# The last batch's inner norms on ScalarE's root and VectorE's reciprocal, and the first batch's projections placed earlier in the front

## The chip, the cores and the metric

One core of a Trainium2 chip runs the whole program. The metric is the device time of one execution in microseconds (us), as the median of several runs; a second number, the span, is what the hardware profiler saw between the first and the last instruction of one profiled execution. The engines are TensorE (PE; its weight loads, PEld, overlap its matmuls), VectorE (DVE), ScalarE (ACT), GpSimd (POOL) and SyncE, whose queue (SPq) issues the DMAs.

## The reference, cut to what matters

16 images are cut into 196 patches each, embedded, and joined with 512 text tokens: 708 tokens of 64 values for each batch. Then

```python
h = concatenate([tok(x), txt], axis=1)
h = h + attn(layernorm(h))              # a linear attention over all tokens
h = h + ffn(layernorm(h))               # four heads, four experts, causal softmax
```

and in the second block, for each of four heads of D = 16 values,

```python
q, k, v = ...                            # sx @ wq, wk, wv, with 4 query experts per head
att = softmax(q k^T * 4 + causal)        # 708 x 708 for each head and expert
mixed = sum_e softmax(gate)_e * (att_e v)
hn = (y - mean(y)) / sqrt(var(y) + 1e-8) * ln_g + ln_b        # y = mixed + resid : norm "y"
hx = fc2(relu(fc1(hn)))
fout = (z - mean(z)) / sqrt(var(z) + 1e-8) * fnorm_g + fnorm_b  # z = hx + hn : norm "z"
out = fout * softmax(fout @ fgate_w.T)
```

The two inner norms, y and z, are over 16 values each: 24 groups (4 heads by 6 token tiles) on each of 128 partitions.

## The kernel before, in words

Every engine has one program written out by hand; semaphores tie them together. Each engine runs its instructions in the order of the program, so an instruction that waits holds up all that stands behind it on its engine.

**The front.** The first block (patch embedding and linear attention) works on pairs of batches in a loop over `step` from -2 to 8. In one step three pairs are at different points: `tk = step + 2` is embedded, `nx = step + 1` is normalised, `mid = step` gets its K, V and Q products, `back = step - 1` is finished. The last instruction for a pair is GpSimd's `H <- H + TMP` (L650), which counts up `h2_done`. TensorE's order in a step is: six transposes of XN (L1391), the Gram products of `back` (L1403, L1406), K (L1417), V (L1421), transposes (L1426), Q (L1435), then the place (step, 0), embedding of `tk` (L1357), the product `t2` of `back` (L1446), the product `q4s` of `mid` (L1454), then the place (step, 1).

**The loop.** The second block has iterations `it` of 88 slots. In iteration `it`, part C does the scores and exponentials of batch `it`, part M the row maxima of batch `it + 1`, part A the norm, the transposes and the Q/K projections of batch `it + 2`, part D1 all that follows the attention of batch `it - 1` (gates, norm y, feed-forward, norm z, final gate, output). Iterations -1 to 16 run one after another once `h2_done` has reached 8. Iteration 16 holds D1 of batch 15 alone, with nothing else to run beside it.

**The early pieces.** Part A of batch 0 would be iteration -2. It is cut at given slots into nine pieces, and each piece is run by every engine at a place (step, half) of the front. Place (step, 0) lies after Q on TensorE, after the copy of KVW (L809) on ScalarE, after KV1 (L1109) on VectorE and before L650 on GpSimd; place (step, 1) is the end of the step on each engine, on GpSimd behind L650. The cuts are slots 0, 5, 10, 12, 17, 20, 31, 41, 65 and 88. In them: norm of the batch (slots 2 to 10), two transposes to XFT (16 and 19, L1244, copied out by ScalarE at L706), the residual product (20, L1292, copied at L709), and six projections (L1304) at slots 22, 31, 38, 45, 65 and 74, numbered 0 to 5 here: 0 and 1 make K, 2 and 3 the first half of Q, 4 and 5 the second. Each projection goes through TensorE, ScalarE's copy out (L718, same slot) and cast to bfloat16 (L730, one slot on), VectorE's remainder (L934, two slots on) and GpSimd's second and third part (L572 and L574, eight slots on), which counts up `q3`. All projections share one PSUM bank, so each waits until ScalarE has copied out the one before.

**SyncE's part.** When `q3` has reached 4, SyncE issues the DMAs that spread the parts of K and of the first half of Q over partitions: six of 177 KB (L453) and six of 44 KB (L456). At `q3` = 6 follows the same for the second half. TensorE's first maxima of the loop (L1191, iteration -1) wait until the first twelve have landed.

**The inner norms** (`inner_norm` on VectorE, y at slot 35 and z at slot 63 of D1): the sum (L875), the centring (L878), ScalarE's square (L748), the reduction to the variance (L881); then GpSimd scales and adds 1e-8 (L599) and raises to the power -0.5 (L602); then VectorE multiplies (L884), applies the gain (L887) and the bias (L890). After z come a transpose (L1250), its copy by ScalarE (L759), the gate product (L1346), three small instructions of VectorE (L991 to L997) and ScalarE's exponential (L762).

Of the kernel before, what the change touches and what calls it, by code (L numbers as in the profile page):

```python
# [19 lines left out]
P = 128  # L20
# [168 lines left out]
def build(nc, a, out):  # L189
    ctx = ExitStack()  # L190
    with ctx:
        signals = {}

        def S(name):

            if name not in signals:
                signals[name] = ctx.enter_context(nc.semaphore(name))
            return signals[name]

        def sb(name, shape, dt=F32, stack=ctx):  # L200
            return stack.enter_context(nc.sbuf_tensor(name, shape, dt))
# [17 lines left out]
        F2R = sb("F2R", [3, 2, E])  # L219
        F2S = sb("F2S", [3, E], BF16)  # L220
        ONES = sb("ONES", [3, P], BF16)
        SEL = part3("sel").rearrange("p (n c) -> p n c", n=HEADS)
        R = sb("R", [P, HEADS, TILES, D])
        GB = part3("gb").rearrange("p (n e) -> p n e", n=HEADS)
# [81 lines left out]
        def it_static(it):  # L306
            return it if isinstance(it, int) else None
# [18 lines left out]
        def early_slots():  # L326

            cuts = (0, A_AT[3] - 1, A_AT[5], TURN_AT[0] - 4, TURN_AT[0] + 1, TURN_AT[1] + 1, PROJ_AT[1], PROJ_AT[2] + 3, PROJ_AT[4], SLOTS)
            places = ((3, 1), (4, 1), (5, 1), (6, 0), (6, 1), (7, 0), (7, 1), (8, 0), (8, 1))
            return {place: cuts[n:n + 2] for n, place in enumerate(places)}  # L330

        def early(eng, iteration, step, half):
# [9 lines left out]
        def done(eng, step, times):  # L342

            group, steps = STEPS[step]
            eng.wait_ge(S(group), (times - 1) * len(steps) + steps.index(step) + 1)
# [148 lines left out]
        def _(pool):  # L494
# [17 lines left out]
            def iteration(it, p, C, M, A, D1, prev_a, first, slots=range(SLOTS)):  # L512
# [24 lines left out]
                for slot in slots:  # L537
# [39 lines left out]
                    if D1:  # L577
# [15 lines left out]
                                                   W4[:, k6, :].rearrange("p k (e o) -> p k e o", o=1).broadcast_to((P, TILES, EXPERTS, D)),  # L593
                                                   ALU.mult).then_inc(S("mixed"), 1)
                        for name, at, v in (("y", Y_AT + 4, 6), ("z", Z_AT + 4, 12)):
                            if slot == at:
                                done(pool, f"{name}_var", b + 1)
                                apart(pool)
                                pool.tensor_scalar(S1[:, v, :], S1[:, v - 1, :], 1.0 / D, INNER_EPS, ALU.mult, ALU.add  # L599
                                                   ).then_inc(S(f"{name}_eps"), 1)  # L600
                                pool.wait_ge(S(f"{name}_eps"), b + 1)
                                pool.tensor_tensor(S1[:, v + 1, :], S1[:, v, :], NEG_HALF, ALU.pow).then_inc(S(f"{name}_rstd"), 1)  # L602
# [55 lines left out]
        def _(act):  # L658
            def iteration(it, p, C, M, A, D1, prev_a, first, slots=range(SLOTS)):
# [25 lines left out]
                for slot in slots:  # L685
# [54 lines left out]
                    if D1:  # L740
                        b = it - 1
                        if slot == DEN_AT + 5:
                            done(act, "gate_sub", b + 1)
                            act.activation(EG, LG, ACT.Exp).then_inc(S("gate_exp"), 1)
                        for name, at in (("y", Y_AT + 2), ("z", Z_AT + 2)):
                            if slot == at:
                                done(act, f"{name}_centred", b + 1)
                                act.activation(AS[:, :, :].rearrange("p t (n d) -> p (t n) d", n=HEADS), YC[:, :, :], ACT.Square  # L748
                                               ).then_inc(S(f"{name}_squared"), 1)
# [85 lines left out]
        def _(dve):  # L835
# [5 lines left out]
            def iteration(it, p, C, M, A, D1, prev_a, first, slots=range(SLOTS)):  # L841
# [27 lines left out]
                def inner_norm(name, b, slot, at, src, v, gain, bias, dst):  # L869
# [10 lines left out]
                        dve.wait_ge(S(f"{name}_squared"), b + 1)  # L880
                        stage(dve.reduce_sum(S1[:, v - 1, :], AS[:, :, :].rearrange("p t (n d) -> p (t n) d", n=HEADS), AX.X), f"{name}_var")  # L881
                    if slot == at + NORM_LAG:
                        dve.wait_ge(S(f"{name}_rstd"), b + 1)
                        stage(dve.tensor_tensor(YC[:, :, :], YC[:, :, :], s1(v + 1), ALU.mult), f"{name}_norm")  # L884
                    if slot == at + NORM_LAG + 1:
                        done(dve, f"{name}_norm", b + 1)
# [148 lines left out]
            def main_weights():  # L1035
# [2 lines left out]
                dve.tensor_copy(IDB[:, :], IDENT).then_inc(S("w_main"), 1)  # L1038
                dve.tensor_copy(MASKB[:, :], part2("mask")).then_inc(S("w_main"), 1)
                dve.wait_ge(S("w3_in"), 16)  # L1040
                dve.memset(ONES[:, :], 1.0).then_inc(S("bias_parts"), 1)
                dve.tensor_copy(F2P[:, 0, :], F2B).then_inc(S("bias_parts"), 1)
                dve.wait_ge(S("bias_parts"), 2)
# [445 lines left out]
```

## Time and profile before

| | |
|---|---|
| time, median of 3 runs | 1475.87 us (1475.08 to 1475.94) |
| the profiled execution's own time | 1478.75 us |
| its span | 1476.9 us |
| TensorE / VectorE / ScalarE / GpSimd busy | 90% / 82% / 63% / 51% of the span |
| mean granted TensorE clock | 0.970 of full speed |
| GpSimd's power -0.5 on 24 columns (L602) | 32 times, 136.9 us in all |
| ScalarE's table loads | 3 |

In the rows of a timeline the columns are: start in us, duration in us, engine, line of the kernel, operation, written tile <- read tiles with shapes, and the count of merged instructions; in brackets how long the engine had been idle before it and what ended that. PEclk 1.00 is the full clock of TensorE (2.4 GHz), 0.50 half of it (1.2 GHz). A row of the view by source line gives the shortest, median and longest duration in ns.

### The profile page before, as it was taken

To read this page: it belongs to the slowest core of one execution; us is meant where nothing else is said; L and a number is where in the kernel's file an instruction comes from. 1 tells how busy PE (TensorE), PEld (TensorE's weight loads), DVE (VectorE), ACT (ScalarE), POOL (GpSimd) and SP (SyncE) were. 2 spreads that over 40 slices of the span, in tenths; PEclk is the share of its full clock that TensorE was granted. 3 is DMA by queue.
4 is the path that set the end of the run, shared out by engine and by line. 5 is a ranking of instruction groups with operands and counts; after the bars stand their busy time and mean duration, and the time that the engine had idled before them with its cause. 6 is when DMAs were issued, how large, how long until landed. Compare 5 with 4: busy or idle time off the path is not lost.

```text
span 1476.9 us, 32155 instructions
## 1 busy us (share of the span) xinstructions
PE 1330.8 (90%) x12106; PEld 787.7 (53%) x12170; DVE 1206.0 (82%) x2375; ACT 925.6 (63%) x2023; POOL 748.0 (51%) x968
## 2 busy tenths in 40 slices
PE   5998579999999999999999999999999999999761
PEld 4886335555555555555555555555545555555331
DVE  6774598788989898989898998989898989888333
ACT  2544137766766677767676767676667767666740
POOL 4543224355555646565645465556565555543542
PEclk8999799999999999999999999999999999999985
DMA  6200651503333333333333333241414233330000
GB/s 237 94 34 2 78 68 21 65 12 45 44 39 49 40 49 39 49 39 49 40 49 39 50 37 51 28 56 21 58 20 56 27 51 37 40 49 2 7 6 5
DMA packets 59634, 65.85 MB, mean 45 GB/s; under 512 B 20312, under 2 KB 58200, under 8 KB 58456
## 3 DMA queue, kind: packets, MB, share of 16 engines
q1 hardware_dynamic: 59048, 62.59, 28.7%
q8 instruction: 97, 1.59, 0.5%
q10 hardware_dynamic: 432, 1.20, 0.2%
q14 instruction: 57, 0.47, 0.1%
HBM read 13.38 MB, written 2.90 MB: 11 GB/s over the span
## 4 chain that ended last, share of the span: by engine, by line
PE 65%; DVE 20%; ACT 6%; issue 4%; POOL 3%; DMA 1%; SPq 0%; POOLq 0%; ACTq 0%; DVEq 0%
PE PS L1214 16%; PE PS L1176 14%; PE PS L1191 12%; DVE NM L852 10%; PE PS L1226 4%; ACT PT L669 3%; PE PS L1194 3%; POOL S L602 2%; PE PS L1304 2%; PE PS L1312 2%; DVE NP L852 1%; PE PS L1357 1%; DVE S L875 1%; DVE YC L878 1%; PE PS L1334 1%
## 5 line engine op out<-in xcount | busy, mean ns | idle before, releaser
L669 ACT ACTIVATE PT<-PS 128x392 f32<-128x392 f32 (+3 forms) x1408 | 685.6, 522 | 239.0 <-PE PS L1176 230.3
L852 DVE TENSOR_REDUCE NM<-PS 128x1 f32<-128x452 f32 (+4 forms) x1216 | 677.9, 587 | 88.2 <-PE PS L1194 48.6
L1191 PE MATMUL PS<-KA,QA 125*128 125x452 bf16 (+5 forms) x2048 | 488.0, 290 | 42.4 <-DVE NM L852 16.1
L1176 PE MATMUL PS<-QA,KA 128*128 128x392 bf16 (+3 forms) x1344 | 459.4, 344 | 38.8 <-ACT PT L669 38.1
L519 POOL TENSOR_SCALAR_AFFINE_SELECT PT<-PT 128x512 f32<-128x512 f32 (+1 forms) x384 | 252.8, 668 | 254.8 <-ACT PT L669 251.8
L1214 PE MATMUL PS<-PT,VA 128*32 128x196 f32 (+4 forms) x5120 | 304.9, 365 | 0.6 <-POOL PT L519 0.6
L1191 PEld LDWEIGHTS PS<-KA,QA 125*128 125x128 bf16 (+1 forms) x2048 | 187.2, 100 | 158.1 <-DVE NM L852 61.3
L1176 PEld LDWEIGHTS PS<-QA,KA 128*128 128x128 bf16 (+1 forms) x1408 | 142.6, 102 | 216.4 <-ACT PT L669 120.5
L1194 PE MATMUL PS<-MASKB,IDB 128*128 128x128 bf16 (+3 forms) x896 | 226.0, 252 | 0.0
L1214 PEld LDWEIGHTS PS<-PT,VA 128*32 128x32 f32 x5120 | 137.1, 109 | 148.1 <-issue 118.9
L602 POOL TENSOR_TENSOR S<-S,NEG_HALF 128x24 f32<-128x24 f32 x32 | 136.9, 4279 | 2.7
L852 DVE TENSOR_REDUCE NP<-PS 128x2 f32<-128x392 f32 (+1 forms) x192 | 112.6, 601 | 30.7 <-PE PS L1194 29.2
L1226 PEld LDWEIGHTS PS<-W3S,OT 128*128 128x128 f32 x768 | 104.8, 193 | 11.7 <-ACT FXT L759 3.3
L1194 PEld LDWEIGHTS PS<-MASKB,IDB 128*128 128x128 bf16 (+1 forms) x896 | 89.2, 100 | 28.3 <-issue 0.6
L1226 PE MATMUL PS<-W3S,OT 128*128 128x84 f32 x768 | 102.7, 270 | 1.2 <-DVE OT L866 1.1
L591 POOL TENSOR_TENSOR MIXP<-RAW,S 128x384 f32<-128x384 f32 x64 | 53.9, 899 | 56.4 <-DVE S L968 56.4
L718 ACT COPY QR<-PS 128x354 f32<-128x354 f32 x96 | 43.6, 454 | 59.2 <-PE PS L1304 59.2
L866 DVE TENSOR_TENSOR OT<-PS,MT 128x708 f32<-128x708 f32 x64 | 57.1, 892 | 16.5 <-PE PS L1214 12.6
L574 POOL TENSOR_TENSOR Q<-QR,Q 128x354 bf16<-128x354 f32 x64 | 63.0, 985 | 5.3
L572 POOL TENSOR_SCALAR Q<-QR 128x354 bf16<-128x354 f32 x64 | 38.1, 595 | 42.6 <-DVE QR L934 40.2
L599 POOL TENSOR_SCALAR S<-S 128x24 f32<-128x24 f32 x32 | 7.0, 219 | 94.1 <-DVE S L881 94.1
L678 ACT COPY RAW<-PS 128x504 f32<-128x504 f32 x64 | 37.1, 580 | 25.6 <-PE PS L1226 25.1
(204 smaller groups left out, 1454.8 us busy)
## 6 DMA issues: line engine op xcount, KB each, us to landing
QA<-Q SPq DMA_DIRECT2D x192, 177.0 KB, 6.4
X<-in_x SPq DMA_DIRECT2D x8, 1176.0 KB, 7.0
KA<-K SPq DMA_DIRECT2D x128, 44.2 KB, 6.8
KA<-K2B SPq DMA_DIRECT2D x64, 44.2 KB, 6.9
MT<-MK SPq DMA_DIRECT2D x64, 44.2 KB, 4.4
out<-OUT SPq DMA_DIRECT2D x16, 160.0 KB
H<-in_txt SPq DMA_DIRECT2D x8, 256.0 KB, 7.5
QA<-NT SPq DMA_DIRECT2D x32, 33.2 KB
```

What stands on the lines that cost most here:

```text
L519: pool.affine_select(out=PT[j][0:r, :, 0:r], in_=PT[j][0:r, :, 0:r], pattern=[[0, EXPERTS], [1, r]], compare_op=ALU.is_ge, fill=0.0, base= ...
L574: pool.tensor_tensor(low, src, mid, ALU.subtract).then_inc(S("q3"), 1)
L591: pool.tensor_tensor(MIXP[:, k6, :, :].rearrange("p k d e -> p k e d"), RAW[:, n, :, 0:RAWC].rearrange("p t (e c) -> p t e c", e=EXPERTS)[ ...
L602: pool.tensor_tensor(S1[:, v + 1, :], S1[:, v, :], NEG_HALF, ALU.pow).then_inc(S(f"{name}_rstd"), 1)
L669: act.activation(PT[j][0:r, e0:e0 + ne, lo - j * P:lo - j * P + w], PS[0:r, ring_bank(S_BANKS, p, slot), 0:ne * w].rearrange("p (e w) -> p ...
L852: dve.tensor_reduce(dst, PS[0:r, ring_bank(M_BANKS, 1 - p, slot), 0:ne * w].rearrange("p (e w) -> p e w", e=ne), AX.X, ALU.max, negate=Tru ...
L866: stage(dve.tensor_tensor(OT[:, 0:SEQ], PS[:, PV_BANK:PV_BANK + 2, :].rearrange("p a w -> p (a w)")[:, 0:SEQ], MT[q][:, n, :], ALU.mult), ...
L1176: pe.matmul(PS[0:r, ring_bank(S_BANKS, p, slot), 0:ne * w], KA[p][:, n, j * P:j * P + r], QA[p][:, h0:h0 + ne, lo:lo + w], start=True, sto ...
L1191: mm = pe.matmul(bank[:, e * w:(e + 1) * w], QA[q][0:P - MROWS, n * EXPERTS + e0 + e, s0:s0 + r], KA[q][0:P - MROWS, n, lo:lo + w], start= ...
L1194: mm = pe.matmul(bank.rearrange("p (e w) -> p e w", e=ne)[:, :, w - r:w], IDB[:, 0:r], MASKB[:, 0:r].rearrange("p (e w) -> p e w", e=1).br ...
L1214: mm = pe.matmul(PS[32 * e:32 * e + 32, PV_BANK + bank, at:at + hi - lo], VA[q][0:r, j, n, :], PT[j][0:r, e, lo - j * P:hi - j * P], start ...
L1226: mm = pe.matmul(side(TILES * SELC)[:, t * SELC:(t + 1) * SELC], OT[:, t * P:(t + 1) * P], SEL[:, n, :], start=True, stop=True)
```

## The change

Two edits. First, in the last batch alone (`it_static(b) == BATCH - 1`, so in iteration 16), GpSimd's two instructions of each inner norm are left out; ScalarE takes the square root of variance / 16 + 1e-8 with the epsilon as a bias tile, and VectorE takes the reciprocal and waits for it before the multiplication. One slot after the gates' exponential, ScalarE takes a root of a spare tile whose result nobody reads. The epsilon tile is filled by VectorE in the front. Second, the places of the nine pieces are moved: the first three by a whole step, the others by half a step.

```diff
             cuts = (0, A_AT[3] - 1, A_AT[5], TURN_AT[0] - 4, TURN_AT[0] + 1, TURN_AT[1] + 1, PROJ_AT[1], PROJ_AT[2] + 3, PROJ_AT[4], SLOTS)
-            places = ((3, 1), (4, 1), (5, 1), (6, 0), (6, 1), (7, 0), (7, 1), (8, 0), (8, 1))
+            places = ((2, 1), (3, 1), (4, 1), (5, 1), (6, 0), (6, 1), (7, 0), (7, 1), (8, 0))
...
                         for name, at, v in (("y", Y_AT + 4, 6), ("z", Z_AT + 4, 12)):
-                            if slot == at:
+                            if slot == at and it_static(b) != BATCH - 1:
                                 done(pool, f"{name}_var", b + 1)
...
+                        if slot == DEN_AT + 6 and it_static(b) == BATCH - 1:
+                            act.wait_ge(S("inner_eps"), 1)
+                            act.activation(SPARE[:, 0:1], EPSI[:, 0:1], ACT.Sqrt)
+                        for name, at, v in (("y", Y_AT + 4, 6), ("z", Z_AT + 4, 12)):
+                            if slot == at and it_static(b) == BATCH - 1:
+                                done(act, f"{name}_var", b + 1)
+                                act.activation(S1[:, v, :], S1[:, v - 1, :], ACT.Sqrt, bias=EPSI[:, 0:1], scale=1.0 / D
+                                               ).then_inc(S("last_std"), 1)
...
                     if slot == at + NORM_LAG:
-                        dve.wait_ge(S(f"{name}_rstd"), b + 1)
+                        if it_static(b) == BATCH - 1:
+                            dve.wait_ge(S("last_std"), 1 if name == "y" else 2)
+                            dve.reciprocal(S1[:, v + 1, :], S1[:, v, :]).then_inc(S("last_rstd"), 1)
+                            dve.wait_ge(S("last_rstd"), 1 if name == "y" else 2)
+                        else:
+                            dve.wait_ge(S(f"{name}_rstd"), b + 1)
                         stage(dve.tensor_tensor(YC[:, :, :], YC[:, :, :], s1(v + 1), ALU.mult), f"{name}_norm")
...
                 dve.wait_ge(S("w3_in"), 16)
+                dve.memset(EPSI[:, :], INNER_EPS).then_inc(S("inner_eps"), 1)
                 dve.memset(ONES[:, :], 1.0).then_inc(S("bias_parts"), 1)
```

The projections by place, before and after:

| piece (slots) | what is in it for TensorE | before | after |
|---|---|---|---|
| 12 to 16 | transpose 1 | (6, 0) | (5, 1) |
| 17 to 19 | transpose 2 | (6, 1) | (6, 0) |
| 20 to 30 | residual product, projection 0 | (7, 0) | (6, 1) |
| 31 to 40 | projections 1, 2 | (7, 1) | (7, 0) |
| 41 to 64 | projection 3 (and GpSimd's parts of 2 and 3) | (8, 0) | (7, 1) |
| 65 to 87 | projections 4, 5 | (8, 1) | (8, 0) |

## Rows read from the trace of the kernel before

**Rows 1.** Windows: length; PE, PEld, DVE, ACT, POOL busy; PEclk; DMA; GB/s

```profile
118.00:131.00 13.00, 11.28 (x82) 9.71 (x80) 3.66 (x9) 6.02 (x15) 1.35 (x3) 1.00 0.01 2
131.00:140.00 9.00, 8.46 (x40) 6.91 (x40) 5.63 (x12) 1.96 (x5) 5.15 (x6) 0.62 0.00 0
...
150.00:160.00 10.00, 0.00 (x0) 0.00 (x0) 0.00 (x0) 0.00 (x0) 1.45 (x3) 0.50 1.11 126
...
300.00:600.00 300.00, 287.30 (x2730) 165.82 (x2747) 270.15 (x536) 209.12 (x459) 170.38 (x222) 1.00 0.29 38
...
1428.00:1477.00 49.00, 9.17 (x33) 6.46 (x33) 15.45 (x32) 3.67 (x8) 14.73 (x11) 0.52 0.02 6
```

**Rows 2.** Timeline, from the fourth q3 to the first maxima of the loop

```profile
144.72 0.49 POOL L572 TENSOR_SCALAR Q<-QR 128x354 bf16<-128x354 f32 x1 [4.82 <-DVE QR L934]
...
145.30 0.85 POOL L574 TENSOR_TENSOR Q<-QR,Q 128x354 bf16<-128x354 f32 x1
...
146.18 3.92 SPq L453 DMA_DIRECT2D QA<-Q  x6
...
153.96 3.84 SPq L453 DMA_DIRECT2D QA<-Q  x6
...
160.37 0.42 PE L1191 MATMUL PS<-KA,QA 125*68 125x68 bf16 x4 [13.74 <-DMA KA<-K]
```

**Rows 3.** Timeline, the end of step 7 and step 8 of the front

```profile
130.97 1.50 PE L1454 MATMUL PS<-KVW,Q4T 128*128 128x2 f32 x12 [1.40 <-ACT Q4T L817]
...
134.25 1.80 POOL L650 TENSOR_TENSOR H<-H,TMP 128x768 f32<-128x768 f32 x1 [2.79 <-issue]
...
137.23 1.00 POOL L574 TENSOR_TENSOR K<-QR,K2B 64x354 bf16<-64x354 f32 x1
...
146.44 2.02 POOL L650 TENSOR_TENSOR H<-H,TMP 128x768 f32<-128x768 f32 x1 [0.29 <-DVE TMP L1138]
```

**Rows 4.** Timeline, steps 6 to 7 of the front

```profile
117.50 0.82 PE L1391 MATMUL PS<-IDENT,XN 128*128 128x128 f32 x6
...
125.78 1.27 PE L1292 MATMUL PS<-W3S,XFT 65*128 65x16 f32 x10
...
127.08 0.24 ACT L709 COPY R<-PS 128x96 f32<-128x96 f32 x1 [1.24 <-PE PS L1292]
127.37 0.86 PE L1304 MATMUL PS<-XFT,WK 128*128 128x354 f32 x2 [0.33 <-ACT R L709]
...
128.27 0.46 ACT L718 COPY QR<-PS 128x354 f32<-128x354 f32 x1 [0.95 <-PE PS L1304]
```

**Rows 5.** Timeline of the last iteration: norms y and z, final gate

```profile
1443.27 0.52 ACT L748 ACTIVATE AS<-YC 128x384 f32<-128x384 f32 x1 [7.88 <-DVE YC L878]
...
1449.08 0.56 DVE L884 TENSOR_TENSOR YC<-YC,S 128x384 f32<-128x384 f32 x1 [4.70 <-POOL S L602]
...
1460.43 0.56 DVE L881 TENSOR_REDUCE S<-AS 128x24 f32<-128x384 f32 x1 [0.59 <-ACT AS L748]
...
1465.68 0.56 DVE L884 TENSOR_TENSOR YC<-YC,S 128x384 f32<-128x384 f32 x1 [4.69 <-POOL S L602]
...
1468.44 0.48 ACT L759 COPY FXT<-PS 128x384 f32<-128x384 f32 x1 [8.04 <-PE PS L1250]
...
1471.17 0.22 ACT L762 ACTIVATE S<-S 128x24 f32<-128x24 f32 x1 [2.25 <-DVE S L997]
```

**Rows 6.** Front's table load; source lines: duration min/median/max ns, first and last start

```profile
17.84 1.28 ACT L799 ACT_TABLE_LOAD   x1
17.85 0.95 DVE L1084 TENSOR_REDUCE ST<-SQ 128x12 f32<-128x768 f32 x1 [0.91 <-ACT SQ L781]
...
L799 ACT ACTIVATE ST<-ST,EPS x8: 292/293/303, 19.1 to 110.4; 128x12 f32<-128x12 f32 x8
...
L964 DVE RECIPROCAL S<-S x16: 285/290/297, 308.9 to 1435.8; 128x24 f32<-128x24 f32 x16
...
L1068 DVE MEMSET WV<- x1: 62/62/62, 21.8 to 21.8; 1x4 f32 x1
```

More of the change, by code:

```diff
@@ L221, in build @@
         ONES = sb("ONES", [3, P], BF16)
+        EPSI = sb("EPSI", [P, 1])
+        SPARE = sb("SPARE", [P, 1])
         SEL = part3("sel").rearrange("p (n c) -> p n c", n=HEADS)
```

## The prediction, made before the changed kernel ran

> **What bounds the kernel now.** I read the views in this order. First the windows by stage [rows 1]: in the loop (one stretch of 300 us stands for it) TensorE is busy 287 of 300 us at the full clock, so nothing at its two ends is hidden by it and nothing there can slow it; but before it lie 10 us in which TensorE, VectorE and ScalarE do nothing at all and the DMA engines are full, and after it 49 us in which TensorE is busy 9 us and all engines together 49: a chain with one instruction at a time. The change touches just these two ends. Then the timeline from the last work of the front to the first of the loop [rows 2]: GpSimd finishes the fourth third part at 146.15 (145.30 + 0.85), SyncE's queue begins at 146.18, and TensorE's first maxima start at 160.37, released by the last DMA of the first twelve after 13.74 us of idling. Hence the entry into the loop is the time of `q3` = 4 plus 14.2 us. Last the timeline of the last iteration [rows 5]: between the variance and the multiplication VectorE stands idle 4.70 us for y and 4.69 for z, both ended by GpSimd's power.
>
> **The change part by part: the tail.** The variance of z ends at 1460.43 + 0.56 = 1460.99, the multiplication starts at 1465.68: 4.69 us; in y VectorE idles 4.70 between the same two instructions [rows 5]. In their place stand one root on ScalarE and one reciprocal on VectorE. The root with scale and bias tile on 12 columns takes 0.293 us [rows 6]; 24 columns are taken as 0.30. The reciprocal on 24 columns takes 0.29 [rows 6]. For the three hand-overs (VectorE to ScalarE, back, and the wait for its own reciprocal) I take 0.03 each, from the gap between SyncE's start and GpSimd's end at 146.15 [rows 2]. New length 0.30 + 0.29 + 0.09 = 0.68. Saved: 4.0 in each norm, 8.0 in all. Bounds of one norm: 0.59 without any gap, and 1.0 with gaps of 0.13; the tail gives 7.4 to 8.2. GpSimd's left-out instructions had nobody else waiting; what is late next is the same chain, as nothing runs beside it.
>
> **Table loads.** ScalarE must change its function table to the root's and back to the exponential's. A load lasts 1.28 us. The front's load started at 17.84, the moment ScalarE was free, while the variance that its root waited for ended only at 18.80 (17.85 + 0.95): the load runs ahead of the wait, and hides under it [rows 6]. The first new load belongs to the spare root and stands right behind the gates' exponential, and before the square of y ScalarE idles 7.88 us [rows 5]: hidden. The second stands ahead of the last exponential: ScalarE ends its copy at 1468.92 and the exponential starts at 1471.17 after 2.25 us of idling [rows 5]; 1.28 fits with 0.97 to spare. So I cost both at nothing; without cover they cost 2.6 us. The row shows 1.28 us for a switch, and the root behind it started at once. The Trainium skill, "ScalarE: Activation LUTs", section "What ACT_TABLE_LOAD costs", puts a switch at about 2.66 us with a drain; by that figure, as an estimate, the last switch would outlast its cover by 0.4 us, and the sum would be 0.4 us smaller.
>
> **The front.** The epsilon tile is one more memset of VectorE in a stretch in which GpSimd's first XN waits for VectorE: 0.06 us (bounds 0 and 0.2) lost [rows 6].
>
> The pieces up to transpose 2 move TensorE work of a few tenths between steps of the front; the sum of it stays. From there I follow the chain. After `q4s` of step 6 TensorE now does the residual product (1.27 us for ten of its twelve matmuls), waits 0.33 for ScalarE's copy of it and does projection 0 (0.86, the last tenths of which overlap with what follows). That is 2.3 us, taken without the overlap, so the transposes of step 7 start 2.3 us later than 117.50 [rows 4]. At (7, 0), where these stood, now stand projections 1 and 2. Projection 2 must wait for ScalarE's copy of 1 (0.46 [rows 4]) and each of them keeps ScalarE for its copy and for a cast that I take as long, so ScalarE's squares behind them end 1.4 us later than before and VectorE's TMP, behind two remainders, a mask and K2N, 1.1 us later. GpSimd's L650 of step 7 runs from 135.35 to 137.15 instead of from 134.25 [rows 3]. Now comes the gain. Projection 3 stands in (7, 1), behind a `q4s` that starts 1.4 us later than 130.97 [rows 3]: it is through TensorE at 134.8 (1.0 us taken, between 0.6 and 1.4, as the clock was 0.62 there [rows 1]), copied and cast by 135.8, its remainder taken by 136.4, or by 137.5 when it collides with L650. GpSimd needs for projection 2 and then 3 after L650 twice 0.49 + 0.85 [rows 2] with small gaps: 137.15 + 2.8 = 139.95, or 140.3 with the third part at 1.00 as in [rows 3]. I take 140.05. So GpSimd, behind L650, is what is late next, not TensorE. `q3` = 4 moves from 146.15 to 140.05: 6.1 us.
>
> SyncE's queue has nothing else to do then, and the DMA engines are idle up to 146, so the 14.2 us behind it stay: TensorE's maxima would start at 154.25. Two more conditions must hold by then. The second twelve DMAs began at 153.96 right behind the first [rows 2]; now their turn comes at 147.9. Projections 4 and 5 in (8, 0) leave TensorE at 143.2 by the same walk (step 8 starts some 0.8 us earlier, as projection 2 no longer stands in front of it), and GpSimd ends both at 146.3: in time. And the loop needs `h2_done` = 8. That was at 148.46 (146.44 + 2.02) [rows 3]. GpSimd's two projections now stand ahead of it, and `t2` stands behind two projections on TensorE; both put it at about 148.5 again: 5.7 us of room. The bounds of the front's gain: 4.5, if contention on GpSimd and VectorE costs 0.5 at each of three places, and 7.2, if L650 of step 7 comes at its old time.
>
> **Sum.** 8.0 + 6.1 - 0.1 = 14.0 us, made against the profiled span of 1476.9 us (its own time 1478.75, so 1.85 lie around the span, untouched, and it is 2.9 above the median). Against the median: 1475.87 - 14.0 = 1461.9 us, 0.95% less. With the bounds (11.8 to 15.4) 1460.5 to 1464.1. A change of this kernel under 0.2% (3 us) can't be told from none.
>
> **The rivals.** (A) The tail gains, the front only in part or not at all: the entry into the loop is held by `h2_done` or by `q3` = 4 all the same, because of queues on GpSimd and ScalarE that I have underrated. For it: after (7, 1) four GpSimd instructions stand in a row behind L650, and every projection stands between ScalarE instructions of the pairs. Against it: `h2_done` would have to be 5.7 us late to decide. It gives 1475.87 - 8.0 = 1467.9 with no gain of the front, 1465 with half of it. (B) The table loads are not hidden, or one of the functions between (the square, the relu, the copies) makes ScalarE load again within the norms: each such load puts 1.28 us, less its cover, on the path. Against it: in the front one load served roots, squares and copies [rows 6]. With two loads exposed: 1464.5. (C) Slower than before: TensorE's clock. After TensorE had idled 1.40 us ahead of 130.97, the stretch 131 to 140 got 0.62 of full speed on average, so 0.50 in most of it [rows 1, 3]. Now (6, 1) and (7, 0) are cut by waits for ScalarE. If the clock stays at 0.50 through steps 6 to 8, each us of TensorE's work there costs another; the stretch 118 to 131 holds 11.3 us of it [rows 1], steps 6 and 7 together so some 23, and from 14 us of it at half clock on, the change gains nothing, and 17 us would make it slower by 0.2%: 1479 to 1485. Against it: the same kind of gap, 0.33 us at 127.37, came while the clock was 1.00 [rows 1, 4], and work of the front that runs late does not move `q3` = 4 beyond what it itself is late. (D) The front gains more than I count (L650 of step 7 is not later, the casts run without contention): 1460.
>
> **How the numbers follow.** The forecast, both ends gaining as worked out, 0.72, at 1461.9 (1460.5 to 1464.1). A 0.13, split between 1465 and 1468. B 0.07. C 0.03. D 0.05. The range takes in the forecast, D, B and the nearer half of A: 1459.3 to 1466.0; outside are the far half of A, C, and a little on either side, about 0.15. Faster by over 0.2%: all but C and a remainder, 0.96; within 0.2% 0.02; slower 0.02.
>
> **What would show it.** In the tail: each gap between L881 and L884 near 0.7 us, a table load right behind the gates' exponential, another right behind the copy L759, ending about 0.9 us before the exponential, and no further one. In the front: transposes of step 7 near 119.8, L650 of step 7 near 135.4, the first L453 near 140.1, the first L1191 near 154.2, the second group of DMAs directly behind the first, and from there on every stage the same length as before. The prediction is wrong if L1191 is held by something other than DMA, if a second load stands in a norm, or if the loop itself changes length.

## The result, and the profile after

| | kernel before | changed kernel |
|---|---|---|
| median, us | 1476.26 (6 runs) | 1468.95 (6 runs, 1465.51 to 1470.39) |
| ratio | | 0.9946 [0.9932, 0.9961] |
| profiled execution, us (its span) | 1478.75 (1476.9) | 1465.51 (1463.3) |

The kernel became faster by 7.3 us of medians, about half of the 14.0 forecast, and 1468.95 lies above the range. The profiled spans differ by 13.6 us, so this one pair of traces would have called the forecast right. It takes the stages and the repeats to see where 7 us went.

The tail first, in the timeline of the changed kernel's last iteration (start, duration, engine, instruction; in brackets the idle time ahead of it and what ended it). It answers to [rows 5].

```profile
1429.85 1.28 ACT L749 ACT_TABLE_LOAD   x1
...
1438.28 0.55 DVE L891 TENSOR_REDUCE S<-AS 128x24 f32<-128x384 f32 x1 [0.59 <-ACT AS L758]
1438.87 0.31 ACT L753 ACTIVATE S<-S,EPSI 128x24 f32<-128x24 f32 x1 [0.62 <-DVE S L891]
1439.21 0.30 DVE L895 RECIPROCAL S<-S 128x24 f32<-128x24 f32 x1 [0.38 <-ACT S L753]
1439.55 0.56 DVE L899 TENSOR_TENSOR YC<-YC,S 128x384 f32<-128x384 f32 x1
...
1450.91 0.55 DVE L891 TENSOR_REDUCE S<-AS 128x24 f32<-128x384 f32 x1 [0.59 <-ACT AS L758]
...
1452.18 0.56 DVE L899 TENSOR_TENSOR YC<-YC,S 128x384 f32<-128x384 f32 x1
...
1455.44 1.28 ACT L772 ACT_TABLE_LOAD   x1
...
1457.67 0.22 ACT L772 ACTIVATE S<-S 128x24 f32<-128x24 f32 x1 [0.95 <-DVE S L1012]
```

Read the gap between the end of L891 and the start of L899: 1438.83 to 1439.55 in y and 1451.46 to 1452.18 in z, 0.72 us each where 4.70 and 4.69 stood. Both table loads lie under other work, the second ending 0.95 us before its exponential. That is the forecast step by step.

The front, in the windows (length, busy us of TensorE, its weight loads, VectorE, ScalarE, GpSimd; granted clock; DMA share; GB/s), answering to [rows 1]:

```profile
118.00:131.00 13.00, 12.31 (x74) 9.97 (x73) 2.83 (x8) 4.53 (x13) 2.42 (x3) 0.87 0.00 1
131.00:140.00 9.00, 7.41 (x42) 6.50 (x43) 7.13 (x13) 4.23 (x9) 3.06 (x3) 0.81 0.01 2
150.00:160.00 10.00, 2.51 (x16) 2.18 (x17) 1.72 (x4) 0.00 (x0) 1.13 (x1) 0.50 1.11 125
300.00:600.00 300.00, 287.48 (x2738) 166.61 (x2756) 270.23 (x538) 210.05 (x462) 172.51 (x226) 1.00 0.30 40
...
119.00:123.00 4.00, 3.67 (x17) 2.96 (x17) 0.79 (x2) 1.80 (x5) 0.14 (x2) 0.57 0.00 0
```

The timeline of the changed front, answering to [rows 2 to 4]:

```profile
116.41 1.50 PE L1470 MATMUL PS<-KVW,Q4T 128*128 128x2 f32 x12 [0.99 <-ACT Q4T L827]
...
119.59 1.55 PE L1320 MATMUL PS<-XFT,WK 128*128 128x354 f32 x2 [0.33 <-ACT R L711]
120.93 1.49 PE L1407 MATMUL PS<-IDENT,XN 128*128 128x128 f32 x6
...
129.88 0.76 PE L1320 MATMUL PS<-XFT,WK 128*128 128x354 f32 x2
...
133.01 0.85 POOL L576 TENSOR_TENSOR K<-QR,K2B 64x354 bf16<-64x354 f32 x1
133.09 1.15 DVE L949 TENSOR_TENSOR QR<-QR,Q 128x354 f32<-128x354 f32 x1 [0.51 <-ACT Q L732]
...
134.79 1.50 PE L1470 MATMUL PS<-KVW,Q4T 128*128 128x2 f32 x12 [1.40 <-ACT Q4T L827]
136.15 1.44 PE L1320 MATMUL PS<-XFT,WQ 128*128 128x354 f32 x2
138.33 1.81 POOL L652 TENSOR_TENSOR H<-H,TMP 128x768 f32<-128x768 f32 x1 [4.47 <-issue]
138.63 1.90 DVE L949 TENSOR_TENSOR QR<-QR,Q 128x354 f32<-128x354 f32 x1 [0.43 <-ACT Q L732]
...
140.11 0.77 POOL L574 TENSOR_SCALAR Q<-QR 128x354 bf16<-128x354 f32 x1
140.96 0.86 POOL L576 TENSOR_TENSOR Q<-QR,Q 128x354 bf16<-128x354 f32 x1
...
142.36 0.86 POOL L576 TENSOR_TENSOR Q<-QR,Q 128x354 bf16<-128x354 f32 x1
143.25 3.92 SPq L455 DMA_DIRECT2D QA<-Q  x6
...
149.32 1.80 POOL L652 TENSOR_TENSOR H<-H,TMP 128x768 f32<-128x768 f32 x1
...
151.03 3.84 SPq L455 DMA_DIRECT2D QA<-Q  x6
...
157.49 0.42 PE L1207 MATMUL PS<-KA,QA 125*68 125x68 bf16 x4 [10.69 <-DMA KA<-K]
```

What to see: the end of the chain is as foreseen. GpSimd finishes the fourth third part at 143.22, SyncE's queue starts at 143.25, and the first maxima start 14.24 us later, released by a DMA. But `q3` = 4 stands at 143.22 and not at 140.05, and each step up to it is late.

Last, four lengths of eleven traces. OT is the tile in which VectorE collects the attention of one head (`OT <- PS,MT`), four times per iteration. A is the start of the first maxima; B, from there to the first OT of batch 0; C, from the first OT to the last; D, from the last OT to the start of the last instruction. k is explained with the loop, below. The kernels called alone or ordered are experiments.

```
trace                      A       B        C       D     k (of 13)
before                  160.37   77.86  1189.76   48.82   5
before, second trace    161.42   75.23  1189.47   48.66   5
changed                 157.49   77.35  1188.40   40.04   1
changed, second         158.28   77.73  1191.66   40.01   9
changed, third          157.13   77.32  1188.59   40.00   4
changed, fourth         157.68   77.32  1188.21   40.03   1
changed, fifth          158.34   75.01  1191.68   40.00   9
tail alone              160.24   77.36  1188.94   40.04   4
places alone            159.44   75.06  1188.42   48.03   3
before, ordered         159.71   77.34  1189.43   48.21   -
changed, ordered        158.74   75.18  1189.39   40.61   -
```

D shrinks by 8.8 us in the first pair, A by 2.9. C, in which nothing was changed, takes 1188.2 to 1191.7 us in five traces of one and the same program.

A also holds the first steps of the front, which end earlier or later from trace to trace whatever the places are: GpSimd's last instruction for the first pair starts between 50.5 and 53.3 us. It is, in the kernel before and in the changed one,

```profile
51.11 1.82 POOL L650 TENSOR_TENSOR H<-H,TMP 128x768 f32<-128x768 f32 x1 [1.78 <-issue]
```

```profile
51.41 1.81 POOL L652 TENSOR_TENSOR H<-H,TMP 128x768 f32<-128x768 f32 x1 [1.77 <-issue]
```

From there to the first maxima it is 109.2 to 109.3 us in the five traces with the old places, and 106.0 to 106.3 in the eleven with the new ones. So the places gain 3.1 us, with little spread, and A differs by more or less than that only with where the front began.

### The profile page after: what moved, and what is told of

The parts are those of the page before. It is cut to its first block, busy times and chain, and to the rows that moved or that the text cites. A ratio compares the mean times of both kernels' runs of the same rounds, so it can differ in the third digit from the quotient of the medians.

```text
span 1463.3 us, 32157 instructions
## 1 busy us (share of the span) xinstructions
PE 1329.3 (91%) x12106; PEld 788.0 (54%) x12170; DVE 1204.2 (82%) x2378; ACT 928.3 (63%) x2028; POOL 742.8 (51%) x964
## 4 chain that ended last, share of the span: by engine, by line
PE 68%; DVE 18%; ACT 6%; issue 5%; POOL 2%; DMA 1%; SPq 0%; ACTq 0%; POOLq 0%; DVEq 0%
PE PS L1230 17%; PE PS L1192 15%; PE PS L1207 13%; DVE NM L862 9%; PE PS L1242 4%; PE PS L1210 4%; ACT PT L671 3%; PE PS L1320 2%; PE PS L1328 2%; PE PS L1373 1%; DVE NP L862 1%; DVE S L885 1%; DVE YC L888 1%; PE PS L1350 1%; DVE OT L876 1%
## 5 line engine op out<-in xcount | busy, mean ns | idle before, releaser
L604 POOL TENSOR_TENSOR S<-S,NEG_HALF 128x24 f32<-128x24 f32 x30 | 128.6, 4288 | 2.5
L1242 PEld LDWEIGHTS PS<-W3S,OT 128*128 128x128 f32 x768 | 104.0, 191 | 11.6 <-ACT FXT L769 3.1
L1242 PE MATMUL PS<-W3S,OT 128*128 128x84 f32 x768 | 101.9, 269 | 1.1 <-DVE OT L876 1.1
L576 POOL TENSOR_TENSOR Q<-QR,Q 128x354 bf16<-128x354 f32 x64 | 63.9, 999 | 5.3
L610 POOL TENSOR_TENSOR OUT<-FO,S 128x384 f32<-128x384 f32 x16 | 13.4, 840 | 81.5 <-DVE S L1021 81.5
```

Of the source, the lines that this page charges most:

```text
L576: pool.tensor_tensor(low, src, mid, ALU.subtract).then_inc(S("q3"), 1)
L1242: mm = pe.matmul(side(TILES * SELC)[:, t * SELC:(t + 1) * SELC], OT[:, t * P:(t + 1) * P], SEL[:, n, :], start=True, stop=True)
```

## The experiments

**1. Each part alone.** Tail alone: the tuple of places is the old one. Places alone: the kernel before with the new tuple.

```diff
-            places = ((3, 1), (4, 1), (5, 1), (6, 0), (6, 1), (7, 0), (7, 1), (8, 0), (8, 1))
+            places = ((2, 1), (3, 1), (4, 1), (5, 1), (6, 0), (6, 1), (7, 0), (7, 1), (8, 0))
```

> The nine pieces of the front are back at their old places; the last batch's inner norms keep root and reciprocal. If the two parts add up and the tail is worth what its two gaps show (each 4.69 us down to 0.72), this is 7.9 us faster than the kernel before, 1468.3 at the median, interval some 1 us wide, and the loop keeps its length. Rival: the tail's gain is larger or smaller by what else the last iteration gets (TensorE's clock there): 6 to 9 us.

> Only the places of the nine pieces are moved; the norms are as before. Theory 1 (the gain at the entry into the loop, 2.9 us in the profiled execution, is kept to the end): 2 to 4 us faster. Theory 2 (the gain differs from execution to execution and is given back in most of them): within 1 us of before, and as the tail alone is worth 7.9 us and the whole change 7.3 us, between 0 and 1 us slower. The prediction's own term was 6.1 us faster.

Measured: tail alone 1472.3 us (6 runs), 0.9969 [0.9958, 0.9981]; places alone 1473.69 (11 runs), 0.9981 [0.9973, 0.999]. The places bring 2.3 us of medians, 2.8 by the ratio (1.5 to 4.0), which fits the 3.1 of their traces. The tail alone brings 3.7, or 4.6 by the ratio (2.8 to 6.2), although D fell by 8.8 in its trace too. So beyond the front's miss some 4 us vanish, and they vanish with the tail's part.

By the mean granted clocks they are not more time at TensorE's half clock. The profiled execution of the tail alone has a span of 1466.6 us at a mean granted clock of 0.973; its five other executions have 1468.9 to 1470.9 us at 0.973 to 0.975. The changed kernel shows the same: 1463.3 us at 0.973, and five others of 1465.5 to 1468.2 at 0.972 to 0.976.

**2. Both kernels once more**, beside those two.

> The changed kernel once more, for a second profiled execution and more times. If the low granted clock falls on other stretches of the front in another execution, the start of the loop's first maxima differs from 157.49 us by more than 0.5 us, and with it the span; if the start is the same to 0.2 us while the span differs by 2 us or more, the difference lies in the loop.

> The kernel before once more, for a second profiled execution. If its entry into the loop is fixed by queues, L1191 starts at 160.4 again within 0.3 us; if it depends on where the low granted clock falls, it starts 0.5 to 2 us off.

Measured: changed 1469.88 (5 runs), 0.996 [0.9947, 0.9974]; before 1477.07 (one run). The second trace of the changed kernel has a span of 1467.7, 4.4 us more than the first, and 3.3 of that lie in C (table). Comparing the two traces iteration by iteration finds one place in the iterations, and another at the loop's end. Two meetings in the second trace, one of each kind:

```profile
558.55 0.93 POOL L574 TENSOR_SCALAR Q<-QR 128x354 bf16<-128x354 f32 x1
558.58 0.54 DVE L905 TENSOR_TENSOR FX<-YC,W3S 128x384 f32<-128x384 f32 x1
559.45 0.51 DVE L949 TENSOR_TENSOR QR<-QR,Q 128x354 f32<-128x354 f32 x1
...
635.45 0.50 POOL L574 TENSOR_SCALAR Q<-QR 128x354 bf16<-128x354 f32 x1
635.48 0.87 DVE L905 TENSOR_TENSOR FX<-YC,W3S 128x384 f32<-128x384 f32 x1
636.68 0.77 DVE L949 TENSOR_TENSOR QR<-QR,Q 128x354 f32<-128x354 f32 x1
```

Once per iteration GpSimd's cast of projection 2 starts some 0.03 us ahead of VectorE's FX. Either the cast is stretched (0.93) and FX runs at 0.54, or the cast runs at 0.50 and FX is stretched to 0.87, which delays the chain through FX. The stretch of the loop that holds it then lasts 21.36 us instead of 20.77: 0.59 more. k counts the long ones among 13 iterations. The source line's view shows the same (min/median/max ns of one):

```profile
L905 DVE TENSOR_TENSOR FX<-YC,W3S x16: 541/542/1252, 326.6 to 1440.7; 128x384 f32<-128x384 f32 x16
```

is the changed kernel's first trace, and the second's

```profile
L905 DVE TENSOR_TENSOR FX<-YC,W3S x16: 542/870/1250, 327.8 to 1445.2; 128x384 f32<-128x384 f32 x16
```

Eight meetings more at 0.59 are 4.7 us, and C differs by only 3.3. Most of the rest is the other place, at the loop's end: between the second and third last OT the first trace takes 17.45 us and the second 15.85, with a granted clock of 0.66 in 1405 to 1410 where the second has 1.00 all through the loop's end, and the last stretch gives 0.4 of that back. The fourth trace of the changed kernel has the same slow stretch, none of the others in the table has it.

**3. Is it the tiles' addresses?** The change adds two small tiles ahead of others, which shifts all that are declared behind them. The kernel before gets the two tiles and nothing else; the changed kernel gets them behind the last of its scratch tiles.

```diff
-        EPSI = sb("EPSI", [P, 1])
-        SPARE = sb("SPARE", [P, 1])
...
         S1 = sb("S1", ...
+        EPSI = sb("EPSI", [P, 1])
+        SPARE = sb("SPARE", [P, 1])
```

> The kernel before with the two new one-column tiles (epsilon and spare) allocated where the change allocates them and used by nobody, so that all tiles behind them lie at other addresses. In the loop, once per iteration VectorE's FX (L890) starts 28 to 31 ns after GpSimd's second part of projection 2 (L572); either FX takes 0.54 us or 0.87 us, and an iteration of the second kind is 0.59 us longer. Theory 1 (the moved addresses tilt this meeting): the loop is 3 to 5 us longer in most executions, median 1479 to 1480. Theory 2 (the tilt comes from elsewhere in the tail part, or by chance): same as before within 1 us, 1476.

> The changed kernel with the two one-column tiles allocated behind all others, so that every other tile keeps the address it had before. Theory 1 (addresses): the loop is as in the kernel before, and the whole gain of the two ends shows: 1465.5 to 1466.5. Theory 2: as the changed kernel, 1469 to 1470.

> The changed kernel with the two small tiles behind all others, once more. Its profiled execution was its slow end (span 1467.2, 6 long iterations and three half-speed stretches in iteration -1); its other spans were 1461.0 to 1464.5. If the count is what the addresses change, this execution has 5 or fewer long iterations; with 7 or more the account by addresses falls.

> The changed kernel with its two small tiles behind all others, on the same chip as e17. If the addresses are what tilts the meeting in timed runs: 3 to 4.5 us faster than e17, 1465 to 1466. If e6 was faster by chance of its chip: within 1 us of e17.

Measured: tiles only, 1476.9 (12 runs), 1.0003 [0.9995, 1.0012]: nothing. Tiles last: 1465.42 (6 runs), 0.9927 [0.9915, 0.994], and 1463.07 in one run: it looked like 3.5 us. The third time it was 1468.29 (5 runs), 0.9937 [0.9925, 0.9949], beside 1468.77 for the changed kernel on the same chip, and k was 5, 2 and 6. (The expectation above that counts 6 for the first of these traces is one too high.) By the rules set ahead, k of 2 speaks for the addresses, 6 and a difference of 0.5 us against them. All executions taken together lie well apart: 12 with the tiles last have a median of 1465.4, 18 of the changed kernel 1469.3; but they come from different chips. So the addresses alone do nothing to the kernel before, and whether they matter in the changed one stays open.

**4. The meeting ordered, in both kernels.** GpSimd's cast waits until VectorE's FX chain of that iteration is through:

```diff
                                 pool.wait_ge(S("q_rest"), 6 * b + idx + 1)
+                                if idx == 2 and D1:
+                                    done(pool, "y_out", it)
```

> The changed kernel, in which GpSimd's second part of projection 2 waits in the loop until VectorE has ended FX, so the two never meet. If the meeting is what spreads the times: all iterations get one length, the spread of the 6 runs shrinks to 2 us or less, and this is e8 minus 10.5 to 12 us (8.8 of the tail with its clock, 2 to 3 of the entry). If the tail's gain is truly smaller than its gaps show, e8 minus 7 us.

> The kernel before with the same wait added. If FX then always takes 0.54 us, the loop has no long iteration left by this cause: against the 3 to 5 long ones of 13 in the profiled executions this is 0 to 3 us faster than before (the cast comes 0.5 us later, which has room unless ScalarE's copies of later projections wait for it); the spread shrinks from 5 us to 2 or 3 us, what is left being the low granted clock in iteration -1.

Measured, on one chip: changed 1466.52 (5 runs, 1465.9 to 1467.39), 0.9933 [0.9921, 0.9945]; before 1477.15 (11 runs), 1.0007 [0.9999, 1.0016]. In these traces the stretch lasts 20.92 us in the first iteration and 20.98 to 21.00 in the twelve others, 0.22 above a short one and 0.37 below a long one. The kernel before became, if anything, slower. The changed kernel is 2.3 to 3.4 us below its three medians without the wait, but those are of other chips; on this chip the only version without the wait was the one with the tiles last, and its median is 1465.42, below 1466.52. So that ordering makes the changed kernel faster is likely and not shown. With both ordered the two differ by 10.6 us of medians.

**5. How far the changed kernel's own runs go.** The same kernel three times more:

> The changed kernel once more, for the count of long iterations. In its two traces so far 1 and 9 of 13 iterations were long by 0.59 us (span 1463.3 and 1467.7). If the count of long iterations is what sets its usual time, an execution near its median of 1469 to 1470 has 7 to 13 of them; if it has 5 or fewer, something else takes the time.

> As e13, one execution more: near the median, 7 to 13 long iterations.

> The changed kernel, timed beside e18 on one chip. Its timed spans so far were 1465.5 to 1469.0 with three profiled ones of 1463.1 to 1463.3. With the meeting ordered (e7) timed and profiled spans agree at 1464.0 to 1465.4, so the extra time should again be in the timed runs here: median 1469 to 1470.

Measured: 1465.21 (one run, k 4), 1465.17 (one run, k 1), 1468.77 (5 runs, 0.9951 [0.9937, 0.9964], k 9). Together with the first two: k of 1, 9, 4, 1 and 9. The first trace, on which a reader would judge the change, was a lucky one: its time of 1465.51 is the lowest of its six runs, and 3.4 us below their median. The third and the fourth execution could not decide their expectations, which were for one near the median; with k of 4 and 1 both came out at 1465.2.

**6. The front: GpSimd's order.** On the ordered kernel, the cut between the pieces of (7, 0) and (7, 1) is moved from slot 41 to 47 on GpSimd alone. So GpSimd's two parts of projection 2 stand at (7, 0), ahead of L650 of step 7, and only those of projection 3 behind it.

```diff
-PROJ_AT[2] + 3, PROJ_AT[4], SLOTS)
+PROJ_AT[2] + 3 + later, PROJ_AT[4], SLOTS)      # later = 6 on GpSimd, else 0
```

> As e7 (the changed kernel with the ordered meeting), but in the front GpSimd's two parts of projection 2 stand in its place (7, 0), ahead of L650 of step 7, instead of behind it. Theory 1 (the fourth q3 is late because four GpSimd instructions queue behind L650): q3 reaches 4 about 1.4 to 1.6 us earlier, the first maxima too, 1465.0 against 1466.5. Theory 2 (it is late because TensorE and ScalarE bring projection 3 late): no gain, as projection 3's remainder (L949) ends at 140.5 and sets the time by itself; at most 0.3 us.

Measured: 1467.31 (4 runs), 0.9939 [0.9924, 0.9954]. In its trace (L952 is the remainder L949, L655 the `H <- H + TMP`):

```profile
138.85 1.80 POOL L655 TENSOR_TENSOR H<-H,TMP 128x768 f32<-128x768 f32 x1 [2.39 <-DVE TMP L1157]
139.00 2.04 DVE L952 TENSOR_TENSOR QR<-QR,Q 128x354 f32<-128x354 f32 x1 [0.23 <-ACT Q L735]
...
141.81 0.86 POOL L579 TENSOR_TENSOR Q<-QR,Q 128x354 bf16<-128x354 f32 x1
...
156.90 0.42 PE L1210 MATMUL PS<-KA,QA 125*68 125x68 bf16 x4 [9.53 <-DMA KA<-K]
```

`q3` = 4 comes at 142.67 and the maxima at 156.90, 1.05 us earlier than in the ordered kernel when both are counted from step 6. The forecast was 1.4 to 1.6. VectorE's remainder of projection 3 took 2.04 us beside L655, where the ordered kernel's took 0.52, and now GpSimd waits for it: the queue is gone and the collision is on the path. None of it is seen in the medians, and in this trace it is lost again in B, 78.84 us here.

**7. The front: the low clock.** No piece at (6, 1); what stood there moves half a step back.

```diff
-            cuts = (..., TURN_AT[1] + 1, PROJ_AT[1], PROJ_AT[2] + 3, PROJ_AT[4], SLOTS)
-            places = (..., (5, 1), (6, 0), (6, 1), (7, 0), (7, 1), (8, 0))
+            cuts = (..., TURN_AT[1] + 1, PROJ_AT[2] + 3, PROJ_AT[4], SLOTS)
+            places = (..., (5, 1), (6, 0), (7, 0), (7, 1), (8, 0))
```

> As e7, but the residual product and projection 0 stand in (7, 0) with projections 1 and 2, as late as before the change, and (6, 1) holds nothing. Theory 1 (the half-speed stretch of 3.4 us in step 7, which the changed kernel has and the one before has not, follows from TensorE's waits in (6, 1)): the stretch is gone or moved behind step 7, transposes of step 7 start at 117.6 instead of 120.9, and the fourth q3 comes no later than in e7 although ScalarE has three projections to copy at (7, 0). Theory 2 (it follows the time since the start): the stretch stays at 119 to 122.6, and q3 is 1 to 2 us later than in e7.

Measured: 1466.7 (4 runs), 0.9938 [0.9924, 0.9953], as the ordered kernel. Its windows:

```profile
119.00:123.00 4.00, 4.00 (x33) 3.67 (x33) 0.00 (x0) 1.45 (x5) 1.20 (x1) 1.00 0.00 0
131.00:135.00 4.00, 3.46 (x14) 2.86 (x14) 2.87 (x5) 2.69 (x5) 2.77 (x4) 0.57 0.02 4
```

The stretch at half clock is gone from 119:123 and stands at 131:135 instead. The maxima start at 158.46, against 158.74, and 105.9 us after the first pair's end, against 106.2. So what the low clock costs is neither avoided nor made worse by the piece at (6, 1).

**8. The front: the projections a whole step forward**, on the ordered kernel, and on the one with the tiles last.

```diff
-            cuts = (..., TURN_AT[0] - 4, TURN_AT[0] + 1, TURN_AT[1] + 1, PROJ_AT[1], PROJ_AT[2] + 3, PROJ_AT[4], SLOTS)
-            places = ((2, 1), (3, 1), (4, 1), (5, 1), (6, 0), (6, 1), (7, 0), (7, 1), (8, 0))
+            cuts = (..., TURN_AT[0] - 4, PROJ_AT[1], PROJ_AT[2] + 3, PROJ_AT[4], SLOTS)
+            places = ((2, 1), (3, 1), (4, 1), (5, 1), (6, 0), (6, 1), (7, 0))
```

> As e7, with the pieces moved forward by a further step at the end: both transposes, the residual product and projection 0 in (5, 1), projections 1 and 2 in (6, 0), 3 in (6, 1), 4 and 5 in (7, 0). The DMAs then run under steps 7 and 8, and the first maxima are released by GpSimd's last L650 instead of by a DMA. That one was at 151.1 in the changed kernel; with up to 2 us of new waits of TensorE for ScalarE's copies in step 5, the maxima start at 149 to 152 instead of 157.5 to 158.7: 6 to 9 us faster than e7, 1457.5 to 1460.5. If TensorE's clock falls for longer because of the waits, 3 us less of it.

> The places of e10 with the tile order of e6 and without the ordered meeting; meant as the fastest version. If the two gains add: e6 (1465.4) minus what e10 gains on e7, 1456.5 to 1459.5, with a wider spread than e10.

Measured: 1464.5 (4 runs), 0.9926 [0.991, 0.9943], and 1463.82 (4 runs, 1461.93 to 1467.36), 0.9919 [0.9904, 0.9934]; the latter is the lowest median of several runs here, 12 us below the kernel before, and its difference from the former is within their intervals. The maxima start at 157.07 and 156.47, not at 149 to 152: `h2_done` decides now, as L652 of step 8 runs from 155.22 to 157.02. The projections delay the steps behind them, and one window shows part of it (here the clock is 0.86, and 1.00 in the changed kernel):

```profile
105.00:117.00 12.00, 10.37 (x66) 8.65 (x66) 4.73 (x8) 4.81 (x12) 3.15 (x3) 0.86 0.01 2
```

In the ordered version `q3` = 4 comes at 132.92, 11.6 us ahead of the ordered kernel's 144.47, and `h2_done` at 157.02, 4.5 us behind its 152.49. Both expectations had put the gain at 6 to 9 us; it was 2.0 over experiment 4, whose runs are of another chip.

**9. The spare root.** It is left out, so the table load belongs to the first inner root. On the ordered kernel:

```diff
-                        if slot == DEN_AT + 6 and it_static(b) == BATCH - 1:
-                            act.wait_ge(S("inner_eps"), 1)
-                            act.activation(SPARE[:, 0:1], EPSI[:, 0:1], ACT.Sqrt)
...
                             if slot == at and it_static(b) == BATCH - 1:
+                                act.wait_ge(S("inner_eps"), 1)
                                 done(act, f"{name}_var", b + 1)
```

> As e7, without the root of the spare tile, so that ScalarE's table for the root is loaded behind the square of y, while VectorE reduces the variance (0.55 us). Expected: the load of 1.28 us starts at the end of the square, y's root starts 0.65 to 0.75 us later than in e7 relative to the variance, the last stretch is 0.7 us longer, 1467.2 against 1466.5. Rival: a switch costs 2.7 us by itself, then 2.1 us longer.

```profile
1438.07 0.55 DVE L891 TENSOR_REDUCE S<-AS 128x24 f32<-128x384 f32 x1 [0.59 <-ACT AS L758]
1438.70 1.28 ACT L753 ACT_TABLE_LOAD   x1 [0.66 <-DVE S L891]
1440.00 0.31 ACT L753 ACTIVATE S<-S,EPSI 128x24 f32<-128x24 f32 x1
...
1440.68 0.56 DVE L899 TENSOR_TENSOR YC<-YC,S 128x384 f32<-128x384 f32 x1
```

Measured: 1466.72 (4 runs), 0.9938 [0.9922, 0.9955], not to be told from the ordered kernel; D 41.99 instead of 40.61. The load did not run ahead of the wait this time: it starts 0.08 us after the variance ends (1438.62), and the gap of y is 2.06 us where 0.72 stood. The expectation had the load start behind the square of y and cost 0.7. An uncovered load costs 1.34 us, and the spare root is what covers it. The Trainium skill, "ScalarE: Activation LUTs", section "What ACT_TABLE_LOAD costs", gives about 2.66 us for a switch with its drain; the trace shows 1.28 for the load, 0.02 to the root behind it, and 1.34 on the path, and the measurement decides.

## Why the prediction was wrong

**The tail was right.** Each gap was put at 0.68 and measured 0.72; the sum of 8.0 stands (2 x 3.98). No load is exposed, and rival B fell. D gained 0.8 more in the first pair because the last L1242 group took 1.54 us instead of 2.33, at the full clock. (The prediction's 49 us of work by all engines behind the loop count the weight loads, which overlap the matmuls; without them it is 43. The chain is the same.)

**The front was mis-sized: 3.1 us for 6.1** (2.9 in the first pair of traces). The walk had the right links and the right last one (GpSimd behind L650 of step 7), but this sum of durations failed:

- The transposes of step 7 were put at 119.8 and started at 120.93. Some 0.3 us of this was there before any of it began (51.41 against 51.11). The rest is the half clock: projection 0 took 1.55 us where 0.86 stood. The pieces up to transpose 2, costed at nothing, did cost nothing there.
- "The sum of TensorE's work stays" held in instructions and not in time. The kernel before has a low stretch behind `q4s` of step 7 only, 131 to 140 at 0.62. The changed kernel has it twice: 119 to 123 at 0.57, right behind `q4s` of step 6, where TensorE had waited for ScalarE (0.99 and 0.33 us), and once more behind 134.79. The first now lies on TensorE's path. From the transposes to projection 1 TensorE needed 8.95 us; before, from the transposes to what stood there, 8.14. Projection 1 started at 129.88 (127.9 by the prediction's walk, 125.64 + 2.3), `q4s` of step 7 at 134.79 (132.4). Projection 3 took 1.44 us, at the upper end that was allowed. This is rival C's mechanism, with some 1.7 us up to projection 1 where 14 would have decided; the forecast took none of it.
- L652 of step 7 ran at 138.33 and not at 135.35: 3.0 of the 3.2 us that are missing. Behind the late projection 1, the collisions of VectorE with GpSimd add to it: the remainder of projection 2 took 1.15 us beside GpSimd's L576 at 133.09 and held up the chain to L652 by 0.6, and behind L652 a cast took 0.77 instead of 0.49. The largest one, 1.90 us for the remainder of projection 3 beside L652, cost nothing here: it ended at 140.53, and the cast that needs it could start only at 141.79. The lower bound had priced three collisions at 0.5 each.

Everything behind `q3` = 4 held: 14.24 us to the maxima (14.2), the second twelve DMAs at 151.03 directly behind the first, and `h2_done` at 151.1 with 6.4 us of room (it had been put at 148.5).

**The loop does not keep its length, and by the sums this weighs as much.** The prediction said that every stage behind the entry keeps its length and stated no bound for it, and that the profiled execution's difference is the medians'. The repeats contradict both: C varies by 3.5 us in one program, and the median of the changed kernel lies 4 us above its luckiest traces. So the prediction's own sign of being wrong, that the loop changes length, did appear. The account:

- forecast 14.0;
- with the meeting ordered in both kernels the difference is 10.6. Missing 3.4, the front's 3.0 to the accuracy of such a difference. The front's part is shown by the traces; that the sum comes out so even is partly luck, as in the ordered pair of traces A differs by 1.0 and B by 2.2;
- left alone it is 7.3. Another 3.3 are missing. If they go into the loop through the meeting, it comes out so: ordering costs the kernel before 1.0 (by the ratio) to 1.7 us (by medians) and gives the changed one 2.3 to 3.4. By 0.59 per long iteration, and 0.22 that an ordered one has over a short one, the kernel before would have 2 or 3 long iterations of 13 in timed runs, and the changed one 9 to 11.

That the meeting costs the changed kernel 3 to 5 us more is therefore argued from sums and not read: the timed executions leave no trace, and the traced ones had k of 5 and 5 before, and 1, 9, 4, 1, 9 after. Why the change tilts it stays open. The tail's part carries it (3.7 us of medians when alone, where its D fell by 8.8), although it stands 1100 us behind the first meetings; whether the addresses have a part in it is open too (experiment 3). The changed kernel's time lies near the 1467.9 that rival A gives without any gain of the front, but that is luck: the front did gain, half of what was forecast, and `h2_done` did not hold it.

B varies in traces of both kernels as well, by as much as the loop does, and the windows say with what. From 166 to 240 us, in the changed kernel's fifth, first and second trace (B 75.01, 77.35 and 77.73):

```profile
166.00:240.00 74.00, 62.45 (x450) 31.73 (x449) 66.59 (x132) 30.60 (x65) 19.57 (x36) 1.00 0.35 45
```

```profile
166.00:240.00 74.00, 63.08 (x436) 31.34 (x438) 65.31 (x129) 29.54 (x63) 18.27 (x33) 0.95 0.34 43
```

```profile
166.00:240.00 74.00, 63.69 (x433) 31.87 (x432) 64.79 (x128) 28.84 (x61) 19.09 (x35) 0.93 0.35 45
```

In all 20 traces B is 75.0 to 75.2 us where TensorE had the full clock there, 77.3 where it had 0.95, and 77.7 to 78.8 where it had 0.93. What decides between them was not tested. By the mean clocks in experiment 1 it is not what makes the changed kernel's timed runs long.

## What to carry to other kernels

Before a gain at a kernel's ends is added up, look in the loop for two engines that start on shared ground within some tens of ns of each other: such a tie has two outcomes, one program shows both, and if one outcome lies on the bound's chain then a change elsewhere may shift the mix by half of what it gains (here 3 of 7 us, by the sums). Order the tie first, in both kernels, on one chip, then measure. And work that is moved forward takes the clock and the neighbours of its new place: price each moved instruction with a row from there, and ask which end of the chain (here `h2_done`) pays for it.

## What the runs showed of the hardware

- Who wins a near tie decides the price. With the cast 0.03 us ahead of FX either instruction was stretched, 0.50 to 0.93 or 0.54 to 0.87, the other hardly, and the order of starts was the same both times. The Trainium skill, "GPSIMD Engine Reference", section "1. Specifications", says that GpSimd's SBUF interfaces are shared with VectorE, with contention for VectorE instructions with two SBUF inputs; FX and the remainder L949 are such, and the traces agree: L949 took 0.51 where it started ahead of GpSimd's third part (559.45), 0.77 where it started behind one (636.68), and 1.90 and 2.04 where it started behind a 128x768 addition.
- A table load ran ahead of its wait in the front [rows 6], and behind it in experiment 9, where two waits stood ahead of the root: 1438.70, after the variance. Whether the second wait is the reason was not tested. The spare root, an instruction of its own ahead of the wait for the variance, put the load under other work.
- The low stretches of TensorE in the front came behind waits, but not every wait brought one: the kernel before waited the same 0.99 us, ahead of 115.81, and kept the full clock from 118 to 131 [rows 1]. Taking the piece away at 119 to 123 brought the full clock there and 0.57 at 131 to 135.
